# A graph layer on one core: prologue re-ordered, the short superblock first, base loads without comparisons, and TensorE transposing the unit matrix in idle ramp ticks

### Which function is being tuned?

```python
h = jnp.maximum(_layernorm(x, axis=-1), 0.0)
agg_src = segment_sum(h[src], dst, num_segments=6250)
agg_edge = segment_sum(edge_attr_128, dst, num_segments=6250)
out = x + relu(concatenate([h, agg_src, agg_edge], axis=1) @ W.T + b)
```

### Which lines change?

The order of VectorE's prologue changes: the comparison of the first tiles is split round the first statistics, the index of the near tiles comes behind the statistics of chunk 1, the search for starts behind those of chunk 5. The keys of the first window come ahead of the last low part. The cast of the destination rows goes from GpSimd into VectorE's subtraction. The base of each batch is loaded from `dst` and not taken through a product, and loaded into registers without bounds comparisons. The superblock of 36 groups becomes the first one and not the last. In ticks below `FIRST_ITEM` (now 20, before 26) in which TensorE turns nothing else, it transposes the unit matrix into a bank that nobody reads. Checks of the input move to later ticks, and the later keys to earlier ones.

```diff
-    CLEAR_AT = {66: 0, 70: 1, 74: 2, 78: 3}
+    CLEAR_AT = {80: 0, 82: 1, 84: 2, 86: 3}
+    KEYS_AT = {24: (1, 0), 27: (1, 1), 30: (1, 2), 33: (1, 3), 39: (2, 0), 42: (2, 1), 45: (2, 2), 48: (2, 3)}
-    SB_SIZE = [min(SBG, GROUPS - s * SBG) for s in range(NSB)]
+    SB_SIZE = [GROUPS - (NSB - 1) * SBG] + [SBG] * (NSB - 1)
+    SB_GROUP = [sum(SB_SIZE[:s]) for s in range(NSB + 1)]
+    SB_END = [SB_GROUP[s + 1] // 2 for s in range(NSB)]
-    LAST_TILE = (NSB - 1) * SBN // P
+    LAST_TILE = SB_GROUP[NSB - 1] * GN // P
-    FIRST_ITEM = SBP + 2
+    FIRST_ITEM = SB_END[0] + 2
-        ITEM_AT[FIRST_ITEM + 2 + (PAIRS - FIRST_ITEM - 6) * g // (GATHERS - 1)] = ("g", COUNT_BATCHES + g)
+        ITEM_AT[FIRST_ITEM + 8 + (PAIRS - FIRST_ITEM - 11) * g // (GATHERS - 1)] = ("g", COUNT_BATCHES + g)
-        first = SBP * (s + 1) + 2
-        ticks = range(first, min(first + SBP - 3, PAIRS)) if s < NSB - 1 else range(PAIRS + 1, PAIRS + 3)
+        ticks = range(SB_END[s] + 2, min(SB_END[s + 1] - 1, PAIRS)) if s < NSB - 1 else range(PAIRS + 1, PAIRS + 7)
-    AHEAD = max(SUM_AT)
+    AHEAD = PAIRS + 4
...
 # SyncE
+            sp.dma_start(base_i[0:1, 0:FULL], at(dst, 0, [[edges, 1], [BATCH, FULL]]), allow_slow_non_contiguous=True).then_inc(s_base, 16)
             sp.dma_start(rows_i[0:FULL, :], dst[0:FULL * BATCH].rearrange("(n e) -> n e", e=BATCH)).then_inc(s_dst, 16)
...
 # GpSimd, in the loop over windows
-                if c == 0:
-                    pool.wait_ge(s_dst, 16)
-                    pool.tensor_copy(rows[0:FULL, :], rows_i[0:FULL, :]).then_inc(s_rowsf, 1)
+                if c == 1:
                     pool.wait_ge(s_src, 16)
                     pool.tensor_copy(srcs[0:GATHERS, :], srcs_i[0:GATHERS, :]).then_inc(s_srcf, 1)
...
 # ScalarE
+            float_lanes(0)
+            for k in range(2):
+                copy_turned_h(k)
+            copy_lanes(0, cnt[1], 0)
             copy_idx()
-            for k in range(4):
-                copy_turned_h(k)
-            float_lanes(0)
-            for k in range(4, 6):
-                copy_turned_h(k)
-            copy_lanes(0, half[1], 3 * P)
-            for k in range(6, TURNED_EARLY):
+            for k in range(2, TURNED_EARLY):
                 copy_turned_h(k)
...
 # VectorE
-            def find_tiles():
+            def find_tiles(c0, c1):
...
-                                                                      max_val=nodes - 1)
+                                                                      max_val=nodes - 1, skip_runtime_bounds_check_because="dst holds nodes, from 0 to nodes - 1")
...
-            find_tiles()
+            nc.vector.tensor_copy(iota_key[:, :, :], iota[:, 0:KEYW].unsqueeze(2).broadcast_to([P, KEYW, 2]))
+            first_of_tiles()
+            find_tiles(0, 4)
             statistics(0)
+            scales(0)
+            find_tiles(4, FTC)
+            statistics(1)
             index_tiles()
-            scales(0)
-            statistics(1)
-            nc.vector.tensor_copy(iota_key[:, :, :], iota[:, 0:KEYW].unsqueeze(2).broadcast_to([P, KEYW, 2]))
             for c in range(1, CHUNKS):
+                scales(c)
                 if c + 1 < CHUNKS:
                     statistics(c + 1)
-                scales(c)
-                low_part(c - 1)
+                if c <= 3:
+                    low_part(c - 1)
                 if c == 3:
+                    find_below(0, 4)
+                if c == 4:
+                    find_below(4, GCH)
                     find_starts()
-            low_part(CHUNKS - 1)
+                if c == 5:
+                    low_part(3)
+            low_part(4)
+            low_part(5)
             for part in range(4):
                 make_keys(0, part)
+            low_part(CHUNKS - 1)
             copy_keys(0)
...
 # TensorE
+            def stay_awake():
+                nc.tensor.transpose(made[:, 0:P], ident[:, :], ident[:, :])
...
+            for k in range(3):
+                turn_h(k)
+            pe.wait_ge(s_tilei, 1)
+            turn_keys(0)
+            turn_lanes(0, cnt[1], 0)
             pe.wait_ge(s_srcf, 1)
...
                 if t in TURN_AT:
                     turn_h(TURN_AT[t])
-                if t == 12:
+                elif t == 8:
                     turn_rel()
+                elif t < FIRST_ITEM:
+                    stay_awake()
```

More of the change, by code:

```diff
@@ L66, in build, with superblock @@
     HOTS = GROUPS // HB
+    SB_END = [SB_GROUP[s + 1] // 2 for s in range(NSB)]
+    def superblock(t):
+        s = next(s for s in range(NSB) if t < SB_END[s])
+        return s, t - SB_GROUP[s] // 2
     COUNT_BATCHES = 44
@@ L125, in build @@
     for s in range(NSB):
-        first = SBP * (s + 1) + 2
-        ticks = range(first, min(first + SBP - 3, PAIRS)) if s < NSB - 1 else range(PAIRS + 1, PAIRS + 3)
+        ticks = range(SB_END[s] + 2, min(SB_END[s + 1] - 1, PAIRS)) if s < NSB - 1 else range(PAIRS + 1, PAIRS + 7)
         for n, t in enumerate(ticks):
             SUM_AT[t] = (s, n * SUMS // len(ticks), (n + 1) * SUMS // len(ticks))
-        SUM_ADD_AT[min(SBP * (s + 2) + 1, PAIRS + 1) if s < NSB - 1 else PAIRS + 4] = s
+        SUM_ADD_AT[min(SB_END[s + 1] + 1, PAIRS + 1) if s < NSB - 1 else max(ticks) + 1] = s
     ITEM_ADD, SUM_ADD, n_add = {}, {}, 0
@@ L150, in needed @@
              if LOW_STEP * i - LOW_BACK < n1 and HIGH_STEP * i + LOW_BACK + W2 > n0]
-        return max(n + [SUM_ADD[s] for s in range(NSB) if s * SBN < n1 and min((s + 1) * SBN, GROUPS * GN) > n0])
+        return max(n + [SUM_ADD[s] for s in range(NSB) if SB_GROUP[s] * GN < n1 and SB_GROUP[s + 1] * GN > n0])
     def needed_edges(q):
@@ L172, in build @@
     TICKS = max(max(FINAL_AT) + 2, max(ITEM_AT) + 3)
-    AHEAD = max(SUM_AT)
-    assert FINALS[NQ - 1] == QUADS.index((LAST_TILE, LAST_TILE // 4 * 4 + 4)) and XL <= 3
+    AHEAD = PAIRS + 4
+    assert FINALS[NQ - 1] == QUADS.index((LAST_TILE, LAST_TILE // 4 * 4 + 4)) and XL <= 4
     assert ADD_TICK[needed_edges(FINALS[NQ - 1])] < AHEAD
@@ L339, in build @@
         s_keyc = sem("keys_copied")
-        s_rowsf = sem("dst_rows_as_float")
         s_srcf = sem("src_rows_as_float")
@@ L344, in build @@
         s_relc = sem("rel_copied")
-        s_basec = sem("bases_copied")
+        s_base = sem("bases_loaded")
         s_srcT = sem("src_turned")
@@ L402, in final_bank @@
         def final_bank(n):
-            return [cnt[0], made, cnt[1]][n - FIRST_LATE] if FIRST_LATE <= n < NQ else made
+            return [cnt[0], made, cnt[1], sums[NSB % 2]][n - FIRST_LATE] if FIRST_LATE <= n < NQ else made
         def node_tiles(a, t0, t1):
@@ L690, in _ @@
                 if t < PAIRS:
-                    s, n = divmod(t, SBP)
+                    s, n = superblock(t)
                     if n == 0 and s >= 2:
@@ L698, in _ @@
                     copy_turned_h(TURN_AT[t])
-                if t == 13:
+                if t == 9:
                     copy_rel()
-                if t == 40:
+                if t == 26:
                     float_lanes(1)
-                if t == 45:
+                if t == 38:
                     copy_lanes(1, made, 0)
-                if t == 47:
+                if t == 41:
                     float_lanes(2)
-                if t == 52:
+                if t == 53:
                     copy_lanes(2, made, 0)
@@ L734, in _, with first_of_tiles @@
             then(nc.vector.tensor_copy(iota_lane[:, :, :], iota[:, 0:P].unsqueeze(2).broadcast_to([P, P, 2])))
-            def find_tiles():
+            def first_of_tiles():
                 dve.wait_ge(s_first, 32)
                 then(nc.vector.tensor_copy(firsts[:, :], first_tiles[:, :, 0]))
-                for c in range(FTC):
+            def find_tiles(c0, c1):
+                for c in range(c0, c1):
                     last = nc.vector.tensor_scalar(later[:, c, :], group5, firsts[:, c:c + 1], None, ALU.is_gt)
-                last.then_inc(s_later, 1)
+                if c1 == FTC:
+                    last.then_inc(s_later, 1)
             def index_tiles():
@@ L749, in rel_of_rows, with shift_of_rows @@
             def rel_of_rows():
-                dve.wait_ge(s_rowsf, 1)
-                then(nc.vector.tensor_copy(lo[0:FULL, :], rows[0:FULL, :].rearrange("n (j e) -> n j e", j=J)[:, :, 0]))
+                dve.wait_ge(s_dst, 16)
+                then(nc.vector.tensor_copy(lo[0:FULL, :], rows_i[0:FULL, :].rearrange("n (j e) -> n j e", j=J)[:, :, 0]))
                 for j in range(J):
-                    r = rows[0:FULL, j * SPAN:(j + 1) * SPAN]
-                    nc.vector.tensor_scalar(r, r, lo[0:FULL, j:j + 1], None, ALU.subtract)
+                    span = slice(j * SPAN, (j + 1) * SPAN)
+                    last = nc.vector.tensor_scalar(rows[0:FULL, span], rows_i[0:FULL, span], lo[0:FULL, j:j + 1], None, ALU.subtract)
+                then(last)
+            def shift_of_rows():
```

(64 more changed lines are left out.)

### Where does the old version spend its time?

How to read it: one execution, slowest core, us unless ns; L and a number is a source line. 1 busy time by engine, 2 the same in 40 slices (tenths; PEclk the granted TensorE clock), 3 DMA queues, 4 the chain that set the end, 5 groups by cost and what they waited for, 6 DMA issues and landing times.

```text
span 491.9 us, 14023 instructions
## 1 busy us (share of the span) xinstructions
PE 426.4 (87%) x5370; PEld 351.6 (71%) x5370; DVE 350.6 (71%) x941; ACT 302.1 (61%) x597; POOL 347.5 (71%) x340
## 2 busy tenths in 40 slices
PE   1005777799899999999999999999999999998995
PEld 1005535578688878887887788878887888887894
DVE  6994767797876877677777767777778678766611
ACT  8859874366875676466655755666567456664510
POOL 2647688777777877777777777777777777777700
PEclk9999958799999999999999999999999999999999
DMA  9876314456667676776776768767777686765211
GB/s 233 207 218 174 83 43 134 143 167 200 181 210 225 197 209 213 216 221 192 234 202 202 196 207 246 215 183 229 214 203 233 174 259 200 226 193 152 57 49 29
DMA packets 74555, 90.61 MB, mean 184 GB/s; under 512 B 7719, under 2 KB 69224, under 8 KB 74487
## 3 DMA queue, kind: packets, MB, share of 16 engines
q1 hardware_dynamic: 63767, 68.47, 46.2%
q0 software_dynamic: 10720, 21.20, 16.3%
HBM read 83.24 MB, written 6.40 MB: 182 GB/s over the span
## 4 chain that ended last, share of the span: by engine, by line
PE 68%; POOL 9%; DVE 8%; issue 5%; ACT 5%; DMA 3%; DVEq 1%; SPq 0%; ACTq 0%
PE bank L1203 27%; PE bank L1248 16%; PE bank L1164 10%; POOL gathered L550 8%; PE bank L1192 4%; PE bank L1222 2%; PE bank L1224 2%; PE bank L1179 2%; PE bank L1223 2%; ACT hx L625 2%; DVE hot L954 2%; ACT counts L695 2%; DMA counts<-in_dst,at_tile_i 1%; POOL counts L550 1%; PE bank L1129 1%
## 5 line engine op out<-in xcount | busy, mean ns | idle before, releaser
L550 POOL DMA_INDIRECT gathered<-h_dram,idx x300 | 314.7, 1049 | 92.4 <-issue 92.1
L695 ACT CAST counts<-bank 128x490 f16<-128x490 f32 x402 | 228.1, 575 | 97.6 <-PE bank L1248 87.5
L1203 PE MATMUL bank<-counts,h 128*128 128x240 f16 (+1 forms) x1666 | 223.9, 265 | 0.0
L1203 PEld LDWEIGHTS bank<-counts,h 128*128 128x128 f16 x1666 | 160.0, 97 | 14.8
L1248 PE MATMUL bank<-hot 128*128 128x245 f16 x804 | 157.7, 279 | 14.8 <-DVE hot L960 7.3
L954 DVE TENSOR_TENSOR hot<-key,iota_key 128x980 f16<-128x980 f16 x201 | 133.5, 664 | 34.1 <-PE bank L1248 31.9
L1248 PEld LDWEIGHTS bank<-hot 128*128 128x128 f16 x804 | 69.1, 101 | 48.2 <-issue 24.4
L960 DVE TENSOR_TENSOR hot<-lane,iota_lane 128x512 f16<-128x512 f16 x201 | 84.4, 420 | 0.0
L941 DVE TENSOR_TENSOR agg<-agg,bank 128x104 f32 x96 | 25.0, 261 | 64.1 <-PE bank L1192 52.8
L687 ACT COPY part<-bank 128x128 f32<-128x128 f32 x96 | 25.4, 265 | 66.8 <-PE bank L1164 46.0
L1164 PE MATMUL bank<-edge_rows,onehot 128*32 128x128 f32 x1662 | 61.6, 281 | 0.0
(11 more groups left out here) (140 smaller groups left out, 279.3 us busy)
## 6 DMA issues: line engine op xcount, KB each, us to landing
edge_rows<-in_edge_attr SPq DMA_DIRECT2D x69, 768.0 KB
gathered<-h_dram,idx POOLq DMA_INDIRECT x300
x_ring<-in_x SPq DMA_DIRECT2D x11, 256.0 KB
result<-x_ring SPq DMA_DIRECT2D x11, 256.0 KB, 2.5
hx<-in_x SPq DMA_DIRECT2D x6, 448.0 KB, 6.8
h_dram<-h SPq DMA_DIRECT2D x6, 448.0 KB
agg<-in_dst SPq DMA_DIRECT2D x1, 414.0 KB
gathered<-in_dst SPq DMA_DIRECT2D x1, 384.0 KB
```

Of the source, the lines that this page charges most:

```text
L550: pool.indirect_dma_start(out=dest, out_offset=None, in_=table, in_offset=bass.IndirectOffsetOnAxis(ap=index, axis=0)).then_inc(done, 16)
L695: nc.scalar.copy(counts[s % 2][:, :, 2 * GN * n:2 * GN * (n + 1)], cnt[t % 2][:, 0:2 * KEYW].rearrange("p (n a) -> p a n", a=TILES)).then_ ...
L1203: last = nc.tensor.matmul(sums[s % 2][:, 0:SB_SIZE[s] * GN], h16[:, n // 2, n % 2, :], counts[s % 2][:, n // 2, 0:SB_SIZE[s] * GN], start= ...
```

### What were the times without the change?

| | us |
|---|---|
| median of 3 runs | 491.53 (491.33 to 491.58) |
| the profiled execution's own time | 493.72 |
| its span in the profile | 491.9 |

### Faster or slower?

The edit cost 1.4% of the run time.

The changed kernel takes 497.89 us (median of 4 runs, 496.33 to 501.02) where the kernel before takes 491.50: ratio 1.0138, interval 1.0095 to 1.018. It is slower by 6.4 us. The two profiled executions differ by less, 495.5 against 491.9 us of span: the profiled one of before was itself 2.2 us over its median, the one of after 0.6 us under. What follows from the traces is the account of these 3.6 us; the other 2.8 us no trace shows.

A forecast was written before the change was run, and what follows sets the result against it. The steady part looked bound by TensorE, with GpSimd's row gathers setting the end. Gathers starting earlier (-0.5 us) and less work behind them (-0.4) gave -0.9 us on 491.5; predicted 490.7 us, range 487.8 to 493.4.

The forecast's parts named there:

- its own terms, -0.5 and -0.4 us: Gathers starting about 0.5 us earlier, and 0.4 us less work behind the second last item; sum -0.9 us.
- GpSimd sets the end: Whole run: TensorE looks binding in the steady part, yet GpSimd's 300 row gathers, 53.3 to 458.2 us, decide the end.
- the lead turns into waits: TensorE's path shortens by perhaps 10 us, but the gathers don't follow, so its lead becomes waits for gathered rows.
- the work at the end: Behind the second last item: +2.5 us wider superblock, about -2 earlier sums, about -0.9 one tick less; together -0.4 us.
- The wider last superblock: End of the run: last superblock 240 wide and not 180, a third more of about 7.6 us, +2.5 us.
- the first step: Start of the gather chain: indices about +2 us, GpSimd savings -2.5 us, so row gathers start about 0.5 us earlier.
- Start indices 2 us later: Prologue: one more chunk of statistics ahead of the start indices, 1.45 + 0.57 us plus its scales, about +2 us.
- The saving on GpSimd: Before the row gathers: destination cast taken off, 1.48 us, and most of a 1.27 us wait; together -2.5 us.
- the second step: Gather chain on GpSimd: row gathers 1.354 us apart, 16.25 us for an item's twelve, with no change forecast.
- the third step: End of the chain: TensorE waits for gathered rows, as before at 447.49 us, with about 44.4 us left from there.

### Why was the prediction wrong?

The forecast was 490.7 us, a little faster (its own terms, -0.5 and -0.4 us on 491.5, give 490.6); the change made the kernel 6.4 us slower, 497.9 against 491.5.

The main cause: TensorE has to wait for rows of h that GpSimd gathers, in 25 items of twelve gathers each, and the change made this chain of gathers later, not earlier, so that what TensorE won turned into waiting. With four of each item's twelve gathers left out, the changed kernel takes 490.0 us (7.9 us less) and the kernel before 491.2 (hardly less than its 491.8 beside it). In the trace of the changed kernel TensorE waits three times for rows, 6.0 us in all, the last time at the 20th item. The gathers of that item end at 381.8 us (379.1 before), TensorE takes its rows at 385.7 us (383.1 before), and from there it needs 109.8 us to the end (108.8 before). That is 2.6 + 1.0 = 3.6 us, the difference of the two traces, 495.5 and 491.9 us. The other 2.8 of the 6.4 us lie between the profiled executions and the medians, and no trace shows them.

**A premise that was too strong.** The prediction began from "GpSimd sets the end" of the kernel before. Without four of twelve gathers that kernel took 491.2 us and not 491.8: the gathers held it by no more than 0.6 us.

**Right: the lead turns into waits.** The prediction said that the gathers do not follow TensorE's earlier start. The first count product begins 4.7 us earlier (about 7 was forecast), and already at the first gathered item TensorE waits 2.9 us for rows.

**Right: the work at the end.** For the way from the second last full item to the end the prediction put 44.4 us less 0.4. It is 43.7 us. The wider last superblock was put at +2.5 us and is 2.45 (10.15 us of sums and not 7.70).

**Wrong, the first step: the start of the chain.** The prediction had the gathers begin 0.5 us earlier; they begin 0.5 us later. Start indices 2 us later was right (the window gathers, which come ahead of the row gathers, begin at 33.2 us, 31.0 before). The saving on GpSimd was put at 2.5 us from a cast taken off (1.48 us) and a wait of 1.27 us; from the first window gather to the first row gather it is 22.25 us before and 20.55 after, so 1.7 us.

**Wrong, the second step: the pace of the chain.** It was taken as fixed at 1.354 us for each gather. It became 1.367 us, which is 2.2 us up to the second last full item and 3.8 us over all 299 steps. Gathers run beside VectorE's building of one-hot matrices: with most of that building left out, they took 0.97 us each from 300 to 440 us where the changed kernel needs 1.04, and the chain ended 14.7 us earlier. That shows the contention. Why the gathers of the changed order were slower than those before, with the same building, is not shown; the runs with all gathers and all of that building had paces between 1.354 and 1.383 us, the unchanged kernel the lowest.

**Wrong, the third step: where TensorE waits last.** The sum let TensorE arrive early at the second last full item and take its rows as they land, 3.6 us after their last gather, as it did before. In the changed kernel it took them 5.2 us after, without a wait, 1.6 us more. Rows had held it for the last time at the 20th item; from there its own queue set the time, with 2.2 us of waits for one-hot matrices where the kernel before had none. So, in the prediction's own terms, 0.5 for the start, 2.2 for the pace, 1.6 for TensorE's coming late and -0.7 for the work at the end: 3.6 us, where it had -0.5, 0, 0 and -0.4.

**Close, but not what held this trace: the last full item.** Behind it stand 29.1 us of work where there were 24.9: 2.45 us for the wider superblock, 2.9 us for one more set of final products, about 1 us less elsewhere. TensorE came to it 2.9 us after its last gather, 7.9 before, and waited in neither trace. When the spacing of the edge items (below) was put back it did wait there, 3.0 us.

**Not seen at all: the ticks between superblocks.** Even with nothing to wait for from GpSimd the change gained only 1.1 us (490.0 against 491.2 with eight gathers each). TensorE works in ticks, and each superblock of them leaves three in which it has only short count products; an edge item (the products of one batch of edge features) in them gives VectorE and ScalarE time to catch up. Before, each such group held one edge item. Putting the short superblock (36 groups of nodes and not 48) first and spreading the items over more ticks left six groups without. With the spacing of before, the same kernel with eight gathers took 482.6 us, 7.5 us less, with 5.8 us of waits for one-hot matrices in place of 10.1. That all of the 7.5 us come from these ticks is not shown: the waits that fell in the traces are 5.3 of 9.0 us. In the changed kernel itself the spacing is hidden: with all gathers the same edit took 499.4 us, no less than the 497.9.

**Two limits, each enough.** Without the gathers' limit the changed kernel takes 490.0 us, with the spacing put back 499.4, with both 482.6, 8.6 us under the kernel before with eight gathers: either limit alone takes most of this gain or all of it. With the short superblock alone put back last, the kernel took 498.5 us: TensorE waited 14.7 us for rows, and the second last full item bound. With that part alone done in the kernel before, it took 501.9 us, and the trace lists no wait for rows but 12.1 us of waits for one-hot matrices, 7.3 before. The loads without comparisons and the turning of the unit matrix were not tried by themselves.

### What carries over to other kernels?

Two engines that end close together are one limit: before moving work of the busy one forward, leave out part of the other's work to see how much it holds, and read at each hand-over whether the consumer waited. The last hand-over with a wait is the one from which the rest of the time counts, and a change can move it. A chain of many equal pieces is shortened by an earlier start, fewer or shorter pieces, or less work behind that hand-over, and its pace is no constant while other engines run beside it. Where a schedule interleaves two periods, a small change of one can empty the ticks that kept the engines level, so compare the tables tick by tick.

### What did the hardware show beyond what was expected?

Gathers that overlap VectorE's building of one-hot matrices last longer: 1.05 us in the mean after 300 us in the changed kernel, 0.965 us with the count matrices left out. VectorE's side shows nothing of it: in the changed kernel with eight gathers of each item the larger one-hot matrix takes 664 ns beside the gathers (300 to 410 us) and 666 ns after the last of them (426 to 470 us). The Trainium skill (SBUF — State Buffer, "Who interferes with whom") says that a VectorE instruction with two inputs in SBUF contends with a GpSimd instruction that reads SBUF. The one-hot matrices of the counts are such instructions, and the indices of the gathers lie in SBUF. The trace agrees in direction for the gathers; that it is this read and not another step of the gather, no run here shows.

TensorE's granted clock, by windows (span, busy times, then PEclk, DMA share, GB/s) of the changed kernel:

```profile
61.00:74.00 13.00, 9.80 (x125) 7.54 (x124) 11.09 (x27) 8.62 (x18) 10.25 (x10) 1.00 0.55 168
74.00:80.00 6.00, 5.47 (x66) 4.16 (x67) 1.87 (x4) 1.68 (x4) 4.69 (x5) 0.50 0.24 57
```

In the changed kernel, which turns the unit matrix in the ramp, the clock stays at 1.00 (2.4 GHz) until 74 us, where it was 0.58 from 61 to 74 us before, and 0.50 in the kernel before with the short superblock first and nothing turned. Then TensorE waits 2.9 us for the first gathered rows, until 74.5 us, and the window from 74 to 80 us is granted 0.50 (1.2 GHz): the 24 gathered products there take 0.83 us, and 0.52 us at 466 us. With eight gathers of each item TensorE does not wait there, and the same window is granted 1.00. What the slower clock cost does not reach the end: at 107.9 us TensorE waited 1.2 us for rows again, so they, and not the clock, set its time there.
